# Sorting edges on one core: how the highest rank in a window is found

## The edit

ScalarE copies the ranks of a block from PSUM to SBUF in 16 bits (`fseen`). VectorE takes the larger of columns 0 to 25 and columns 24 to 49 of each tile (`fbest`), and then the maximum of these 26 columns. The second step stands between the two multiplications by lane numbers. TensorE may overwrite the ranks in PSUM once ScalarE has copied them. ScalarE's loop over the chunks has its first two turns ahead of it, since the copy of a block follows the selector of the next one.

```diff
+        fseen = carve(2 * TC * WK, f16, L).rearrange("p (k t w) -> p k t w", k=2, w=WK)
+        fbest = carve(2 * TC * BE, f16, L).rearrange("p (k t w) -> p k t w", k=2, w=BE)
...
+                def ranks_seen(m, g):
+
+                    k = g % 2
+                    act.wait_ge(s_fp, m * 4 + (g + 3))
+                    act.wait_ge(s_ff, m * 4 + (g + 1))
+                    nc.scalar.copy(fseen[:, k, :, :].rearrange("p (q t) w -> p q (t w)", q=2), ps[0:L, 6:8, 0:TC // 2 * WK]).then_inc(s_fe, 1)
+
+                def chunk_rows(m, k, ahead):
+                    before_tiles(m, k)
+                    for g in range(SEG):
+                        block_rows(m, g)
+                        if g:
+                            ranks_seen(m, g - 1)
+                        elif ahead is not None:
+                            ranks_seen(ahead, SEG - 1)
+
+                chunk_rows(0, 0, None)
+                chunk_rows(1, 1, 0)
+                with act.Fori(0, NL // 2 - 1) as i:
                     for k in range(2):
-                        before_tiles(i * 2 + k, k)
-                        for g in range(SEG):
-                            block_rows(i * 2 + k, g)
+                        chunk_rows(i * 2 + (k + 2), k, i * 2 + (k + 1))
+                ranks_seen(NL - 1, SEG - 1)
...
                 def ranks(m, g, km):
...
-                    pe.wait_ge(s_fu, m * 4 + (g + 1))
+                    pe.wait_ge(s_fe, m * 4 + (g + 1))
...
                     k = g % 2
                     n = m * 4 + g
-                    dve.wait_ge(s_fp, n + 3)
-                    v.reduce_max(frank[:, k, :].rearrange("p (q t) -> p q t", q=2), ps[0:L, 6:8, 0:TC // 2 * WK].rearrange("p q (t w) -> p q t w", w=WK), AX.X).then_inc(s_fu, 1)
+                    dve.wait_ge(s_fe, n + 2)
+                    v.tensor_tensor(fbest[:, k, :, :], fseen[:, k, :, 0:BE], fseen[:, k, :, WK - BE:WK], ALU.max).then_inc(s_ff, 1)
                     dve.wait_ge(s_fw, n + 1)
                     dve.wait_ge(s_fx, n + 1)
                     for s in range(2):
                         last = v.tensor_tensor(fmv[:, k, :, s, :].rearrange("p t (w j) -> p t w j", j=2), fow[:, k, :, :].rearrange("p t (w j) -> p t w j", j=2),
                                                flan[:, s, bass.ds(m * TC + g * TS, TC), :].unsqueeze(2).broadcast_to([L, TC, B, 2]), ALU.mult)
+                        if s == 0:
+                            dve.wait_ge(s_ff, n + 3)
+                            v.reduce_max(frank[:, k, :], fbest[:, k, :, :], AX.X).then_inc(s_fu, 1)
                     last.then_inc(s_fm, 1)
-                    dve.wait_ge(s_fu, n + 2)
+                    dve.wait_ge(s_fu, n + 1)
```

More of the change, by code:

```diff
@@ L309, in gnn_kernel @@
         s_fu = sem("s_fu")
+        s_fe = sem("s_fe")
+        s_ff = sem("s_ff")
         s_fo = sem("s_fo")
@@ L401, in block_rows @@
                     nc.scalar.copy(fsel[:, g % 2, :, :], fseg[:, bass.ds(m + g * NL, 1), :].rearrange("p o h -> p (o h)").unsqueeze(2).broadcast_to([P, 2, L])).then_inc(s_fs, 1)
-                with act.Fori(0, NL // 2) as i:
+                def ranks_seen(m, g):
[14 more added lines that the diff above has]
+                with act.Fori(0, NL // 2 - 1) as i:
                     for k in range(2):
-                        before_tiles(i * 2 + k, k)
-                        for g in range(SEG):
-                            block_rows(i * 2 + k, g)
+                        chunk_rows(i * 2 + (k + 2), k, i * 2 + (k + 1))
+                ranks_seen(NL - 1, SEG - 1)
         def program_sort_pe(pe):
@@ L457, in program_sort_pe @@
                 pe.sem_inc(s_fx, 2)
+                pe.sem_inc(s_fe, 1)
                 def ranks(m, g, km):
@@ L653, in program_sort_dve @@
                 f.wait()
-                dve.sem_inc(s_fu, 1)
+                dve.sem_inc(s_ff, 2)
                 def window(m, g):
```

## What the kernel has to compute

```python
h = jnp.maximum(_layernorm(x, axis=-1), 0.0)
x = x + _L0_gnn_ref(h, edge_index, L0_gnn_W1, ...)   # 4 x: out[dst] += (h @ W)[src] * norm
h = jnp.maximum(_layernorm(x, axis=-1), 0.0)
x = x + _L1_gnn_ref(h, edge_index, L1_gnn_Wf1, ...)  # 2 x: sigmoid(z @ Wf) * softplus(z @ Ws), z = [x[dst], x[src]]
return x
```

## The kernel as it stood

| what | us |
|---|---|
| median of 3 runs | 1874.43 (1873.9 to 1875.53) |
| the profiled execution | 1873.29 |
| its span | 1871.5 |
| placement, 118.5 to 356.8 us | 238.30 |
| in it: VectorE busy | 235.56 |
| in it: TensorE busy | 161.05 |
| in it: ScalarE busy | 19.73 |

### One profiled run, no edit

How to read it: one execution, slowest core, us unless ns; L and a number is a source line. 1 busy time by engine, 2 the same in 40 slices (tenths; PEclk the granted TensorE clock), 3 DMA queues, 4 the chain that set the end, 5 groups by cost and what they waited for, 6 DMA issues and landing times.

```text
span 1871.5 us, 60848 instructions
## 1 busy us (share of the span) xinstructions
PE 1559.3 (83%) x24762; PEld 1479.8 (79%) x24763; DVE 1516.3 (81%) x2037; ACT 986.7 (53%) x1366; POOL 339.2 (18%) x209
## 2 busy tenths in 40 slices
PE   2346667546759889899999999999899999999995
PEld 2335556446649789897999999999889999999995
DVE  8899999889984444465898889888858898988886
ACT  0100000046551100104888888888758888888885
POOL 0000000000000000000333333333303333333332
PEclk9998887879989899897999999999999999999998
DMA  2000000035530000002666666666436666666663
GB/s 69 0 1 2 0 0 0 3 119 205 201 153 2 1 1 1 2 1 81 229 216 229 221 223 219 225 221 220 157 101 221 226 220 225 222 221 221 220 222 98
DMA packets 80856, 243.38 MB, mean 130 GB/s; under 512 B 15632, under 2 KB 16216, under 8 KB 80782
## 3 DMA queue, kind: packets, MB, share of 16 engines
q1 hardware_dynamic: 80781, 242.31, 37.8%
HBM read 208.50 MB, written 33.78 MB: 129 GB/s over the span
## 4 chain that ended last, share of the span: by engine, by line
issue 44%; PE 19%; DVE 18%; POOL 13%; DMA 3%; ACT 2%; DVEq 1%; POOLq 0%; SPq 0%; ACTq 0%
POOL arena L1014 13%; PE ps L1221 11%; DVE l L1450 3%; DMA dst_onehots<-l 3%; DVE arena L667 2%; DVE arena L671 2%; PE ps L1315 2%; DVE arena L659 1%; DVE arena L601 1%; PE ps L1286 1%; PE ps L430 1%; DVE arena L593 1%; PE ps L1238 1%; PE ps L1334 0%; DVE arena L595 0%
## 5 line engine op out<-in xcount | busy, mean ns | idle before, releaser
L1334 PE MATMUL ps<-arena 128*128 128x128 bf16 x7500 | 728.9, 219 | 17.3 <-DVE arena L1699 17.2
L1337 PE MATMUL ps<-arena 128*128 (+1 forms) x5700 | 628.2, 219 | 0.0
L1014 POOL TENSOR_TENSOR arena<-arena 128x576 f32<-128x576 f32 x200 | 336.7, 1684 | 1501.8 <-DVE arena L1711 1501.8
L1334 PEld LDWEIGHTS ps<-arena 128*128 128x128 bf16 x7500 | 498.0, 98 | 35.2 <-DVE arena L1699 25.0
L1337 PEld LDWEIGHTS ps<-arena 128*128 128x128 bf16 x5700 | 397.9, 98 | 0.0
L1145 ACT ACTIVATE arena<-arena 128x1152 f32<-128x1152 f32 x200 | 243.8, 1219 | 6.4
L1221 PE MATMUL ps<-gs,arena 128*128 128x192 bf16 x2500 | 220.7, 251 | 27.0 <-DVEq L1540 27.0
L1221 PEld LDWEIGHTS ps<-gs,arena 128*128 128x128 f16 x2500 | 213.0, 100 | 29.9 <-DVEq L1539 27.7
L1349 PE MATMUL ps<-arena 128*128 128x192 bf16 x1900 | 196.9, 248 | 11.9 <-POOL arena L1014 11.9
L1699 DVE SCALAR_TENSOR_TENSOR arena<-ps,arena 128x576 f32<-128x576 f32 x200 | 157.5, 788 | 59.8 <-ACT arena L1145 59.8
L1656 DVE TENSOR_SCALAR arena<-arena,iota_p 128x2688 bf16<-128x2688 bf16 x200 | 189.0, 945 | 2.8 <-DMA arena<-lane_rows 2.7
(11 more groups left out here) (226 smaller groups left out, 1582.3 us busy)
## 6 DMA issues: line engine op xcount, KB each, us to landing
arena<-lane_rows SPq DMA_DIRECT2D x150, 672.0 KB, 3.9
arena<-dst_onehots SPq DMA_DIRECT2D x150, 288.0 KB, 3.5
arena<-lane_rows SPq DMA_DIRECT2D x50, 800.0 KB, 4.3
arena<-dst_onehots SPq DMA_DIRECT2D x50, 352.0 KB, 3.3
dst_onehots<-l SPq DMA_DIRECT2D x25, 352.0 KB, 2.2
dst_onehots<-l SPq DMA_DIRECT2D x25, 288.0 KB, 2.1
dst_onehots<-extra SPq DMA_DIRECT2D x25, 288.0 KB, 2.1
dst_onehots<-both SPq DMA_DIRECT2D x25, 288.0 KB, 2.1
```

The lines of the kernel that those rows point to most:

```text
L1014: g.tensor_tensor(part(j, n, 2), part(j, n, 1), top(part(j, n, 1)), ALU.subtract).then_inc(s_r2, 1)
L1334: t_.matmul(o, w_, PQ[:, b, 1, k, :], start=i == 0 and k == 0, stop=False)
L1337: last = t_.matmul(o, osT[:, u, ne + t, :], r, start=False, stop=k == 2)
```

## Timing with the edit

The kernel needs nearly the same time, 0.22% less.

The kernel after the change took 1870.69 us (median of 20 runs, 1868.14 to 1872.94), the kernel before 1874.55 us (median of 20 runs, 1873.9 to 1876.44). The ratio is 0.9978, with a 95% interval of 0.9972 to 0.9985: 3.9 us faster.

The account below looks back on a forecast made before the run. VectorE was taken to set the pace of the placement's 40 blocks. A saving of 6.5 us, less 2.5 us of waits and 1 us in the first block, gave a gain of 3 to 4 us: 1870.6 us, range 1866.5 to 1876.

Parts of the forecast that it names:

- a gain of 6.5 us on VectorE: Placement's 40 blocks: fold and shorter maximum take 1.03 us for 1.19 us, 0.16 us a block, 6.5 us in all.
- a loss of about 3.5 us to waits: Placement: VectorE waits for ScalarE's copy, 2.5 us over blocks with a lowered clock and 1 us in the first block.
- The outcome given the best chance: Whole kernel: faster, chance 0.50, against 0.36 for within 0.2% and 0.14 for slower.
- The fold's rate: VectorE, each placement block: 520 columns folded at the 16-bit rate of the window comparison, 0.42 us.
- the way to a slower kernel: Placement: fold runs at the maximum's rate, 0.69 us, each block 0.11 us longer, kernel about 1882 us; slower had chance 0.14.
- The maximum's price: VectorE, each placement block: 1.05 ns a column and about 0.14 us fixed, so 520 columns take about 0.69 us.
- The one overlap more: VectorE, each placement block: neighbouring instructions overlap by 0.08 us, and one instruction more gains one overlap more.
- The copy: ScalarE, between ranks and fold: 1000 columns take about 1.05 us and fit the usual block's 1.84 us.

Follow-up runs that it names:

- the profiled execution of the changed kernel: The changed kernel as it stands, in its first trace, against the kernel before; 1872.69 us, with a span of 1870.9 us.
- a second execution: The changed kernel run again with no edit, for another trace; 1869.82 us, one execution, with a span of 1868.0 us.

## Looking back

### Why the prediction held, and where its terms were off

The prediction was 1870.6 us, by a gain of 6.5 us on VectorE and a loss of about 3.5 us to waits; measured were 1870.69 us against 1874.55 us. The direction and the mechanism held; that the number is met to 0.1 us is luck. The two terms give a gain of 3.0 us, and the forecast stood 3.8 us below the 1874.43 us known then, a step that the prediction did not work out; the waits were set too long by 0.9 and 1.6 us in the two executions read below. The outcome given the best chance, a gain of over 0.2%, came by a hair: the ratio is 0.9978, and its interval (0.9972 to 0.9985) lies on both sides of that line.

**The main cause.** VectorE sets the pace of the placement's 40 blocks, and each block became 0.16 us shorter, 5.89 us in place of 6.06 us, which is the forecast 6.5 us over 40 blocks. A maximum over 1000 columns (1192 ns) gave way to a fold of 520 columns, the larger of two overlapping halves of each tile's 50 columns (423 ns), and a maximum over the 520 that are left (688 ns); by start-to-start times that is 0.94 us for 1.11 us. Shown by experiment: with the 16-bit copy kept and the fold alone taken out, the maximum took 1189 ns, a block 6.05 us, and the kernel 1877.0 us, 1.7 us slower than the 1875.26 us of the kernel before beside it.

**The fold's rate.** The prediction put the fold at 0.42 us, from another 16-bit operation on two tiles, and named as the way to a slower kernel that it might run at the maximum's rate, 0.69 us, with a time of 1882 us. It took 423 ns. With the copy kept in 32 bits it took 695 ns, and the kernel 1880.61 us: the named danger was real in kind and in size, and the 16-bit copy is what avoids it. The Trainium skill states in "VectorE: DVE Perf Modes", in the section on the perf-mode tier table, that `tensor_tensor` runs at twice the base rate on bf16 data in SBUF and at the base rate on fp32 data, and that `tensor_reduce` has the base rate alone. The traces agree, with f16 in place of bf16: 423 against 695 ns for the fold, 1189 against 1192 ns for the maximum.

**The maximum's price.** Forecast as 0.69 us for 520 columns, by the lengths of two maxima over 1000 and 1600 columns; it took 688 ns. The one overlap more, 0.08 us, came too: 423 and 688 ns of length cost 0.34 and 0.60 us.

**The copy.** ScalarE's copy was forecast as 1.05 us, hidden in 1.84 us between the end of the ranks and VectorE's next step on them; it took 992 ns, and in 37 of 40 blocks VectorE did not wait for it. The hiding place is not large: with the copy made twice, which delays it by about 0.9 us, 21 blocks waited, and the kernel took 1887.07 us. How much is left hangs on TensorE's products ahead of the ranks: the copy ended 1.6 us ahead of the fold behind products of 2.54 us (granted clock 1.00), and came 0.30 us too late behind products of 3.79 us (0.59).

**The step that was mis-sized is the waits.** VectorE was to wait 0.3 to 0.5 us for the copy in one block of six, 2.5 us in all, and 1 us more in the first block. In the profiled execution of the changed kernel two blocks waited, 0.36 and 0.30 us, 0.7 us in all, and in a second execution two also, 0.9 us in all. I had read the spare time of one slow block, 0.8 us, and given it to every sixth. Leaving the first block aside, the trace of the kernel before has so little in only one other block:

```profile
232.10 0.64 PE L470 MATMUL ps<-arena 128*125 128x250 f16 x2
...
233.54 1.19 DVE L667 TENSOR_REDUCE arena<-ps 125x20 f32<-125x1000 f32 x1
```

In the other 37 blocks the ranks ended 1.42 us or more ahead of the maximum, enough for a copy of 992 ns. The first block was off the other way in the first of the two executions: it waited 2.49 us, against 0.59 us in the kernel before, 1.9 us more, and its ranks took longer (0.64 us a pair of matmuls, against 0.39 us). In the second, with 0.39 us a pair, it waited 1.62 us, 1.0 us more, as forecast. The slow first block is no rarity: with the fold left out and with the copy in 32 bits it also waited 2.49 us. In sum 2.6 and 1.9 us were lost where 3.5 us were forecast. So VectorE's stretch gained 3.8 and 4.4 us, more than the 3.0 us that the two terms give.

**What the prediction did not have** is that an execution can lose part of the gain again behind the placement. In the first execution of the changed kernel TensorE's last 80 products and the six matmuls behind them cost 1.4 us more than in the kernel before, at granted clocks of 0.50 and 0.53; in the second it was 0.3 us more, at 0.57 and 0.99. The layers behind took 1.6 and 0.6 us longer, and no run shows why. So the spans of these two executions are 0.6 and 3.5 us shorter than that of before, where the placement alone gained 3.8 and 4.4 us. The 20 runs of the changed kernel spread over 4.8 us, and the gain of 3.9 us is that of their median.

### What to carry to other kernels

The maximum over 1000 columns cost the same from PSUM in 32 bits as from SBUF in 16 bits (1192 and 1189 ns), so moving the data alone gained nothing; folding its halves first paid with the 16-bit fold (423 ns) and lost with the 32-bit one (695 ns), and even the first won only 0.16 us of 1.11 us. Price a step that is split by the distance from start to start, not by the sum of lengths (1.11 us of lengths cost 0.94 us). A copy given to an idle engine is free only within the time between its input and its first use: measure that time in every block, count the slow ones instead of taking one for a share of all, and add the first block, which has little to hide it behind.

### What the runs showed of the hardware

The flush of six matmuls of 512 columns took 2.69 us in one execution of the changed kernel, and 1.24 us by the five records in another. The rows of these stretches (stretch, its length, the busy time of TensorE and of its weight loads, of VectorE, ScalarE and GpSimd, then the granted clock, the DMA share and GB/s), the first trace first:

```profile
359.90:362.60 2.70, 2.70 (x11) 0.77 (x8) 0.00 (x0) 0.00 (x0) 0.00 (x0) 0.53 0.03 9
```

```profile
359.40:360.70 1.30, 1.24 (x5) 0.39 (x4) 0.00 (x0) 0.00 (x0) 0.00 (x0) 0.99 0.06 13
```

The granted clock was 0.53 and 0.99 of full speed, near the lower level of 1.2 GHz and at the upper of 2.4 GHz. In both executions TensorE had been idle ahead of the last products (3.17 us in the first, 2.68 us in the second) and then ran them at 0.50 and 0.57; in the second the clock rose in time for the flush, in the first it did not.

The granted clock of a stretch does not always tell how fast its matmuls ran. The ranks of the first block took 0.64 us a pair in the first of these executions and 0.39 us in the second, and the granted clock reads 1.00 in both:

```profile
118.06 0.64 PE L492 MATMUL ps<-arena 128*125 128x250 f16 x2
117.60:119.60 2.00, 1.95 (x6) 1.16 (x6) 0.52 (x1) 0.01 (x1) 0.00 (x0) 1.00 0.00 0
```

```profile
117.64 0.39 PE L492 MATMUL ps<-arena 128*125 128x250 f16 x2
117.40:118.50 1.10, 1.07 (x6) 0.67 (x6) 0.51 (x1) 0.00 (x0) 0.00 (x0) 1.00 0.00 0
```

Later in the placement pairs of 0.64 us do go with a lower reading (0.50 from 363.00 to 365.30 us in the kernel with the copy made twice). Whether the first block's matmuls were slow by the clock, with the reading wrong so early in the trace, or by something else is not settled.
